# Squares for the key and query norms on VectorE, and transposes spread over four PSUM banks

## The diff under test

The squares move from ACT (activation Square) to DVE (a multiplication of the tile by itself). The transposed groups of one block go to banks 4, 5, 6 and 7, one each, and only the first transpose of a block waits: for the square and for the norms of the block before. The square waits for the transposes of the block before, which read sqst. The arithmetic of the sums and maxima is as it was.

```diff
     def _norms(sqtile, ntiles, maxdst, fo, sqg):
-        for b4 in range(ntiles // 4):
-            bank = 4 + (b4 % 2)
+        nb = ntiles // 4
+        for b4 in range(nb):
+            bank = 4 + b4
+            boff = 0
             for j in range(4):
...
-                    waits=[(sS, sqg), (vS, vS.n)] if j == 0 else [],
+                    waits=[(vS, sqg), (vS, nrm_free[0])] if (j == 0 and b4 == 0) else [],
                     inc=tS if j == 3 else None)
...
+        nrm_free[0] = vS.n
...
-                        sqg = st("scalar", lambda s: s.activation(
-                            out=sqst[:, :], in_=kev[:, :], func=AF.Square,
-                            bias=0.0, scale=1.0),
-                            waits=[(sS, evd), (vS, vS.n)], inc=sS)
+                        sqg = st("vector", lambda v: v.tensor_mul(
+                            sqst[:, :], kev[:, :], kev[:, :]),
+                            waits=[(sS, evd), (vS, vS.n), (tS, nrm_tr[0])], inc=vS)
                         if sub >= 13:
                             _norms(sqst, 16, kmax, fo, sqg)
+                        nrm_tr[0] = tS.n
...
-                        sqg = st("scalar", lambda s, fo=fo: s.activation(
-                            out=sqst[:, 0:1024], in_=qT[:, fo * 1024:(fo + 1) * 1024],
-                            func=AF.Square, bias=0.0, scale=1.0),
-                            waits=[(sS, evd), (vS, vS.n)], inc=sS)
+                        sqg = st("vector", lambda v, fo=fo: v.tensor_mul(
+                            sqst[:, 0:1024], qT[:, fo * 1024:(fo + 1) * 1024],
+                            qT[:, fo * 1024:(fo + 1) * 1024]),
+                            waits=[(sS, evd), (vS, vS.n), (tS, nrm_tr[0])], inc=vS)
                         if sub >= 13:
                             _norms(sqst, 8, qmax, fo, sqg)
+                        nrm_tr[0] = tS.n
```

More of the change, by code:

```diff
@@ L232, in build @@
         setup_done = sS.n
+    nrm_free = [0]
+    nrm_tr = [0]
     def _norms(sqtile, ntiles, maxdst, fo, sqg):
-        for b4 in range(ntiles // 4):
-            bank = 4 + (b4 % 2)
+        nb = ntiles // 4
+        for b4 in range(nb):
+            bank = 4 + b4
+            boff = 0
             for j in range(4):
-                st("tensor", lambda t, b4=b4, j=j, bank=bank, sqtile=sqtile: t.transpose(
-                    bkb(bank)[:, j * 128:(j + 1) * 128],
+                st("tensor", lambda t, b4=b4, j=j, bank=bank, boff=boff, sqtile=sqtile: t.transpose(
+                    bkb(bank)[:, boff + j * 128:boff + (j + 1) * 128],
                     sqtile[:, (b4 * 4 + j) * 128:(b4 * 4 + j + 1) * 128],
                     identb[:, :]),
-                    waits=[(sS, sqg), (vS, vS.n)] if j == 0 else [],
+                    waits=[(vS, sqg), (vS, nrm_free[0])] if (j == 0 and b4 == 0) else [],
                     inc=tS if j == 3 else None)
             trc = tS.n
-            st("vector", lambda v, bank=bank: v.reduce_sum(
+            st("vector", lambda v, bank=bank, boff=boff: v.reduce_sum(
                 out=scr.ap().rearrange("p (a b) -> p a b", b=2)[:, 0:4, :],
-                in_=bkb(bank)[:, 0:512].rearrange("p (i h f) -> p i h f", h=2, f=64),
+                in_=bkb(bank)[:, boff:boff + 512].rearrange("p (i h f) -> p i h f", h=2, f=64),
                 axis=AX.X), waits=[(tS, trc), (vS, vS.n)], inc=vS)
```

## The computation

```python
x = x + attn(layernorm(x))
x = x + ffn(layernorm(x))

q = x @ Wq + bq; k = x @ Wk + bk; v = x @ Wv + bv
q, k, v = (to_heads(q), to_heads(k), to_heads(v))
scores = jnp.einsum('bdsh,bdth->bdst', q, k) / SCALE
weights = jax.nn.softmax(scores, axis=-1)
feats = jnp.einsum('bdst,bdth->bdsh', weights, v)
...
feats @ Wo + bo
...
gate = jax.nn.silu(_qlinear(x, wq_gate, s_gate))
up = _qlinear(x, wq_up, s_up)
_qlinear(gate * up, wq_down, s_down)
```

## Where the time went without the edit

| | us |
|---|---|
| measured, median of 2 runs (4466.35 and 4670.57) | 4568.46 |
| the profiled execution's own time | 4464.47 |
| its span on the slowest core (core 4) | 4462.9 |
| spans of the 8 cores | 4446.9 to 4462.9 |
| PE busy (76% of the span) | 3402.2 |
| ACT busy (42%) | 1871.2 |
| DVE busy (22%) | 993.1 |

### Its profile

The page is one execution under the profiler, slowest core; times in us unless marked ns, Lnnn a source line. Parts: engine busy times, 40 slices in busy tenths (PEclk is TensorE's granted clock), DMA queues, the critical chain, the costliest instruction groups (busy, mean ns, idle before and its releaser), DMA issues.

```text
span 4462.9 us, 44576 instructions; the slowest of 8 cores (4446.9 to 4462.9 us)
## 1 busy us (share of the span) xinstructions
PE 3402.2 (76%) x15237; PEld 1404.6 (31%) x15237; DVE 993.1 (22%) x1268; ACT 1871.2 (42%) x1594; POOL 196.8 (4%) x253
## 2 busy tenths in 40 slices
PE   2566788865377668848888888888858799999997
PEld 1233333322133333312222222222213344444443
DVE  4211100012511110001222122221232332322223
ACT  2222222232322222208888888888851313113111
POOL 0000011100000002130000000000000000000000
PEclk9877899987577789979999999999979799999998
DMA  3211123222311113241121121211123336336333
GB/s 133 90 66 57 57 82 88 82 75 82 135 57 57 57 62 91 79 117 35 27 45 24 27 46 27 46 24 27 27 90 107 138 113 226 114 113 226 113 114 142
DMA packets 260949, 370.10 MB, mean 83 GB/s; under 512 B 142114, under 2 KB 142208, under 8 KB 246656
## 3 DMA queue, kind: packets, MB, share of 16 engines
q1 hardware_dynamic: 245888, 322.99, 23.6%
q0 software_dynamic: 14848, 44.27, 3.2%
HBM read 325.14 MB, written 42.07 MB: 82 GB/s over the span
## 4 chain that ended last, share of the span: by engine, by line
PE 65%; ACT 18%; DVE 7%; issue 6%; DMA 2%; POOL 1%; DVEq 0%; ACTq 0%; SPq 0%; POOLq 0%
PE PSA L360 25%; ACT pt L554 13%; PE PSA L537 7%; PE PSA L801 7%; PE PSA L759 7%; PE PSA L769 7%; PE PSA L565 6%; PE PSA L645 3%; PE PSA L238 2%; DVE scr L245 2%; ACT kev L376 2%; ACT sqst L386 1%; DVE stat L273 1%; DMA xst<-xb 1%; PE PSA L397 1%
## 5 line engine op out<-in xcount | busy, mean ns | idle before, releaser
L554 ACT ACTIVATE pt<-PSA,biasB 128x1024 bf16<-128x1024 f32 x1024 | 1088.4, 1110 | 180.6 <-PE PSA L565 123.9
L360 PE MATMUL PSA<-lnxT,wbf 128*128 128x512 bf16 x4608 | 1127.3, 410 | 1.5 <-DVE lnxT L310 1.5
L537 PE MATMUL PSA<-qT,kp 128*128 128x512 bf16 x2048 | 602.4, 377 | 265.8 <-ACT pt L554 208.6
L360 PEld LDWEIGHTS PSA<-lnxT,wbf 128*128 128x128 bf16 x4608 | 477.9, 105 | 617.4 <-issue 160.2
L565 PE MATMUL PSA<-pt,va 128*128 128x512 bf16 x2048 | 607.8, 378 | 24.8 <-ACT pt L554 24.5
L537 PEld LDWEIGHTS PSA<-qT,kp 128*128 128x128 bf16 x2048 | 133.2, 96 | 722.2 <-issue 714.8
L376 ACT ACTIVATE kev<-PSA,bks 128x1024 bf16<-128x1024 f32 x64 | 71.3, 1113 | 653.3 <-PE PSA L360 653.3
L238 PE MATMUL PSA<-identb,sqst 128*128 128x128 bf16 x640 | 86.8, 283 | 336.4 <-DVE kmax L253 149.6
L759 PE MATMUL PSA<-ln2xT,wgb 128*128 128x512 bf16 x1408 | 313.0, 381 | 2.9 <-ACT wgb L737 2.9
L769 PE MATMUL PSA<-ln2xT,wub 128*128 128x512 bf16 x1408 | 311.1, 379 | 0.0
L245 DVE TENSOR_REDUCE scr<-PSA 128x8 f32<-128x512 bf16 x160 | 110.7, 692 | 876.6 <-PE PSA L238 876.6
(11 more groups left out here) (100 smaller groups left out, 1980.2 us busy)
## 6 DMA issues: line engine op xcount, KB each, us to landing
wdi<-wd SPq DMA_DIRECT2D x44, 1024.0 KB, 5.0
xst<-xb SPq DMA_DIRECT2D x32, 1024.0 KB, 5.1
kslab<-kev POOLq DMA_DIRECT2D x32, 512.0 KB, 3.5
vslab<-vts POOLq DMA_DIRECT2D x128, 128.0 KB, 3.9
kp<-kslab SPq DMA_DIRECT2D x32, 512.0 KB, 6.4
va<-vslab SPq DMA_DIRECT2D x128, 128.0 KB, 3.3
owst<-wo SPq DMA_DIRECT2D x4, 4096.0 KB, 13.5
res<-xb SPq DMA_DIRECT2D x8, 1024.0 KB, 21.6
```

The lines of the kernel that those rows point to most:

```text
L360: st("tensor", lambda t, pb=pb, nh=nh, fo=fo, fi=fi, mvw=mvw: t.matmul(bkf(pb + nh), wbf[fo % 2][:, fi * 128:(fi + 1) * 128], mvw, start=( ...
L537: st("tensor", lambda t, p=p, h2=h2, c=c, qh=qh: t.matmul(bkf((0 if c % 2 == 0 else 2) + qh), kp[p % 2][:, h2 * TB + c * 128: h2 * TB + (c ...
L554: e = st("scalar", lambda s, p=p, c=c, d=d: s.activation(out=pt[c % 2][:, :], in_=bkf(0 if c % 2 == 0 else 2, 2), func=AF.Exp, bias=biasB[ ...
```

## Forecast, written ahead of the run

The prediction took TensorE in the k and q stages to be bound by the serial tail behind each block; savings of 180 (k tails), 29 (q tails) and 29 us (clock), summed as 238 off 4464, gave 4228 us, range 4150 to 4320.

## On the chip

The edit saved 6.4% of the run time.

| | before | after |
|---|---|---|
| median of all executions, us | 4468.38 (10 runs) | 4304.50 (12 runs) |
| lowest, us | 4463.93 | 4164.87 |
| the profiled execution's own time, us | 4464.47 | 4167.34 |
| its span on the slowest core, us | 4462.9 (core 4) | 4165.7 (core 6) |
| granted TensorE clock over that span | 0.910 | 0.944 |

The ratio is 0.9361, 95% interval 0.9314 to 0.9409: the kernel is 6.4% faster. In some executions of both kernels the cores of one die ran at a lower granted clock than the others; the ratio leaves these out, the medians do not. What follows compares the two profiled executions, 297.1 us apart.

The account below looks back on a forecast made before the run.

Parts of the forecast that it names:

- the rounds through VectorE: k and q stages: transpose groups 2.13 us apart in a k block, each waiting for the previous sums and maxima; change removes these waits.
- Where it acts: k and q stages: the serial tail lies on the chain 32 times for k blocks and 16 times for q blocks.
- VectorE's sums: k block: DVE's sums, now behind the matmuls, have 14 us or more to finish.
- The tail of a k block: Square start to next block's matmuls: 2.7 to 5.0 us, likeliest 3.5, instead of 9.13; saves 5.6 a block, 180 in all.
- The tail of a q block: q stage: 1.9 us instead of 3.74, 16 times; saves 29 us.
- The clock: k block matmuls: a shorter gap gives back 0.9 us a block, about 29 us.
- The way to the other side: k blocks: unbroken pause keeps clock low, 64 matmuls take 27.7 us, 5.5 net lost each, about 4640 us; chance of slower 0.01.

## Looking back

### Why the prediction was right, and where its sum was short

The forecast was 4228 us with a range of 4150 to 4320, from a saving of 238 us. The kernel became faster by 6.4% (ratio 0.9361, 0.9314 to 0.9409), and between the profiled executions 297 us were saved, so the saving was 59 us larger than forecast. (The terms of the forecast, 180, 29 and 29 us, add up to 238, which from 4464 leaves 4226 and not 4228.)

**The main cause is that the rounds through VectorE left the path to the next block's matmuls.** Each group of four transposes used to wait for the sums and maxima of the group before it, 2.13 us a round, while TensorE, which works in program order, held back the next block. With only the waits and the banks changed, and the squares left on ScalarE, the kernel took 4218.5 us, 245.9 of the 297.1 us saved: some 208 of that are shorter tails (5.6 us in each of 32 k blocks, 1.8 in each of 16 q blocks), the rest faster matmuls. With only the squares moved, and the rounds left in place, it took 4435.0 us, 29.5 us less than before.

**Where it acts: right.** All the saving lies ahead of attention: 248 us in the two stages of k blocks (the stages of the first and second half became 123.8 and 117.2 us shorter, the stretch from the last k square to the last copy of v 7.1) and 54 from the first square of q to the last; from attention to the end the times are 2455.7 and 2455.0 us. VectorE's sums, now beside the matmuls, delay nothing, as the forecast had it. In one k block the matmuls began at 337.78, and the last sum starts 3.1 us later (start us, us, engine, line, operation, tiles, form, count):

```profile
340.85 0.69 DVE L250 TENSOR_REDUCE scr<-PSA 128x8 f32<-128x512 bf16 x1
```

TensorE next needs those banks after the block.

**The tail of a k block: right, and some 24 us short.** The tail is the time from the start of a block's square to the next block's matmuls. The forecast put it at 3.5 us instead of 9.13, 180 us in all. It is 2.54 to 2.95 us, which saves about 6.4 a block, 204 us for 32. The forecast took a middle between full and half rate for the square and for the transposes, and both came out at the better end: 1.23 us for the square, 1.05 to 1.24 for 16 transposes.

**The tail of a q block: right, and some 6 us short.** Forecast 1.9 us instead of 3.74; measured 1.56, which saves about 35 us over 16 blocks instead of 29.

**The clock: the term that was mis-sized.** The forecast gave the k blocks 0.9 us each for a higher clock, 29 us, and the q blocks nothing. Between 190 and 455 us the matmuls of a k block took 16.1 us on average before (9 blocks on the chain) and 14.4 after (13 blocks), that is 1.7 us each, some 54 us for 32; those of a q block went from about 8.5 to about 7.1, 22 us for 16. Together that is about 76 us instead of 29. (With 204 and 35 for the tails this makes 315, where the stages of k and q became 302 us shorter: read from a few blocks, the terms are good to some 15 us.) The forecast had the sign and the mechanism, and the rows for more: it saw 8.50 us for the 32 matmuls of a q block beside 13.83 for the 64 of a v block, and left the q blocks out. That TensorE's pauses slow the matmuls behind them is shown: with the kernel before left as it was, but its pauses filled with matmuls that nobody reads, the 64 matmuls took 13.97 us and the kernel 4359.4, 105.1 us less than before although TensorE did more work.

**The two parts of the change help each other through the clock.** Alone they save 245.9 and 29.5 us, together 297.1, 22 more than their sum. With the squares on ScalarE the 64 matmuls of a k block averaged 15.1 us from 200 to 455 us (12 blocks) and the 32 of a q block 7.6, with the whole change 14.4 and 7.1. With the rounds left in place the move of the squares took less off them: 15.8 us instead of 16.1 in a k block, and nothing in a q block, whose 32 took 8.7. The shorter square makes the pause before the transposes shorter; that this is the reason is argued, and no run shows it. The kernel with the squares on ScalarE took 4262.7 us in another execution, so the size of this 22 us is less sure than the other terms.

**The way to the other side: refuted.** The forecast's strongest rival was that one unbroken pause leaves the clock low through the whole next block, 27.7 us for its 64 matmuls and about 4640 us in all. In the changed kernel TensorE's pause before the transposes is some 3 us long, and the 64 matmuls take 14.4 us on average. With four more squares in each k block the pause was 8.36 us, the 64 matmuls took 15.1 us on average (9 blocks) and the kernel 4381.9.

What stays open is why neighbouring k blocks of the changed kernel take 13.83 and about 15.1 us by turns although their tails do the same work; in one of the slower blocks the 16 transposes took 1.24 us, in the faster one behind it 1.05, so the difference is there before the matmuls begin. And four banks without a wait were tried only together; whether two banks with a looser wait would do was not tried.

### What to carry to other kernels

When an engine that works in program order has small steps of a reduction between its large blocks, look at what each step waits for: give the steps buffers of their own, so that only the first waits, and the reduction runs beside the next block. Price the pause twice, once by its length and once by the slower matmuls behind it; compare the same matmuls behind a short pause in the same trace to get the second price, and apply it to every stage that has the pause. The move of an operation to a faster engine is worth at least the difference of the two durations on the chain, here 0.68 us in a k block: it saved 29.5 us with the rounds in place and 51.2 with them gone.

### What the runs showed of the hardware that was not expected

Small transposes between the pauses did not keep the clock up here. In the kernel before TensorE had something to do every 2.13 us of a 9.13 us tail (four transposes, 0.6 us), and the next 64 matmuls took 16.1 us on average; with one unbroken pause in a tail of 8.7 us they took 15.1 (9 blocks). The broken tail was no better for the clock than the unbroken one; with its pauses filled with 512-column matmuls the block took 13.97 us.

The loss differs from block to block at the same work: with the waits and banks alone changed, the blocks between 200 and 455 us took 14.74, 14.99, 15.24, 15.47, 15.51 and 15.51 us one after another, then 13.83, and then 14.74 again.
